# One exponential for two score steps in a fused attention and feed-forward layer

### What does this kernel compute?

```python
# three tiers of heads, 24 heads of 64 in all; lower blocks of the weights are zero
scores = jnp.einsum('bhqd,bhkd->bhqk', Qh, Kh) / jnp.sqrt(jnp.float32(dk))
scores = jnp.where(causal, scores, jnp.float32(-1e+30))
attn = jax.nn.softmax(scores, axis=-1)
out = jnp.einsum('bhqk,bhkd->bhqd', attn, Vh)
...
x = _layernorm(x + attention(x))                      # x is (4, 4096, 2048)
h = silu(x @ w_gate) * (x @ w_up)                     # (4, 4096, 8192)
h = the two largest |h| of each group of four, the rest zero
x = _layernorm(x + h @ w_down)
```

### What does the change do?

The two exponentials of a pair of steps become one, over banks 0 to 3 and 2048 columns. Its result goes to one of two places of 2048 columns, where each step had one of five places of 1024. The semaphore of the exponentials counts pairs: scores of a pair wait for the exponential of the pair before, and masks and values of a step for the exponential of its pair. The exponential waits for the scores of both steps, and for the values of the pair two back.

```diff
         for m in (n, n + 1):
             emit("sc", m)
-            emit("exp", m)
+        emit("exp", n)
...
     def eslot(n):
-        return A(e_o + (n % 5) * 1024, 1024)
+        return A(e_o + (n % 4) * 1024, 1024)
...
         if n >= 2:
-            t.wait_ge(s_exp, n - 1)
+            t.wait_ge(s_exp, n // 2)
...
     def pe_values(t, n):
         u = STEP_UNIT[n]
-        t.wait_ge(s_exp, n + 1)
+        t.wait_ge(s_exp, n // 2 + 1)
...
                 n = k[0]
-                a.wait_ge(s_sc, n + 1)
-                if n >= 5:
-                    a.wait_ge(s_av, n - 4)
-                a.activation(eslot(n), banks(2 * (n % 2), 2), AF.Exp, scale=0.125).then_inc(s_exp, 1)
+                a.wait_ge(s_sc, n + 2)
+                if n >= 4:
+                    a.wait_ge(s_av, n - 2)
+                a.activation(A(e_o + (n % 4) * 1024, 2048), banks(0, 4), AF.Exp, scale=0.125).then_inc(s_exp, 1)
...
-        v.wait_ge(s_exp, n + 1)
+        v.wait_ge(s_exp, n // 2 + 1)
...
-                        t.wait_ge(s_exp, NSTEP)
+                        t.wait_ge(s_exp, NSTEP // 2)
```

### Where does the old version spend its time?

The page is one execution under the profiler, slowest core; times in us unless marked ns, Lnnn a source line. Parts: engine busy times, 40 slices in busy tenths (PEclk is TensorE's granted clock), DMA queues, the critical chain, the costliest instruction groups (busy, mean ns, idle before and its releaser), DMA issues.

```text
span 4339.6 us, 52029 instructions; the slowest of 8 cores (4284.0 to 4339.6 us)
## 1 busy us (share of the span) xinstructions
PE 4221.1 (97%) x20240; PEld 1847.2 (43%) x20240; DVE 1147.5 (26%) x1801; ACT 1035.0 (24%) x1058; POOL 226.8 (5%) x421
## 2 busy tenths in 40 slices
PE   8999999999799989999999999999999999999998
PEld 2334444444333334444444444444444444444443
DVE  3321222223235433222222210002442222220002
ACT  0005777776677840000000000000000000000000
POOL 0000000000000000000000000000000000000000
PEclk8889999999999999999999999999999999999999
DMA  8782423325523325444444444445554444444443
GB/s 145 139 165 62 88 63 82 71 62 127 128 89 106 89 67 95 77 78 75 76 78 77 75 78 73 73 75 120 112 107 78 76 75 78 77 74 76 75 73 107
DMA packets 138827, 384.02 MB, mean 88 GB/s; under 512 B 10736, under 2 KB 59568, under 8 KB 134624
## 3 DMA queue, kind: packets, MB, share of 16 engines
q0 software_dynamic: 70480, 257.19, 35.5%
q1 hardware_dynamic: 68112, 123.51, 8.9%
HBM read 578.94 MB, written 58.88 MB: 147 GB/s over the span
## 4 chain that ended last, share of the span: by engine, by line
PE 92%; ACT 3%; DMA 2%; issue 2%; DVE 1%; POOL 0%; ACTq 0%; SPq 0%; DVEq 0%; POOLq 0%
PE ps L963 41%; PE ps L986 20%; PE ps L626 7%; PE ps L651 5%; PE ps L612 4%; PE ps L647 4%; PE ps L660 3%; ACT ar L682 3%; PE ps L485 1%; PE ps L502 1%; PE ps L478 1%; DMA ar<-w1k 1%; PE ps L471 1%; DMA rspill<-ar 1%; PE ps L1000 1%
## 5 line engine op out<-in xcount | busy, mean ns | idle before, releaser
L963 PE MATMUL ps<-ar 128*128 128x512 bf16 x8192 | 1771.5, 379 | 5.1 <-DVE ar L1031 4.4
L963 PEld LDWEIGHTS ps<-ar 128*128 128x128 bf16 x8192 | 802.0, 98 | 974.4 <-issue 10.2
L986 PE MATMUL ps<-ar 128*128 128x512 bf16 x4096 | 888.9, 379 | 0.0
L682 ACT ACTIVATE ar<-ps 128x1024 bf16<-128x1024 f32 x816 | 786.4, 1022 | 328.5 <-PE ps L612 326.0
L1011 ACT ACTIVATE ar<-ps 128x1024 bf16<-128x1024 f32 x128 | 131.1, 1025 | 2064.8 <-PE ps L963 2064.7
L986 PEld LDWEIGHTS ps<-ar 128*128 128x128 bf16 x4096 | 400.8, 98 | 483.3
L1116 DVE TENSOR_TENSOR ar<-ps,ar 128x1024 bf16<-128x1024 f32 x128 | 156.7, 1224 | 1210.6 <-PE ps L963 1210.6
L626 PE MATMUL ps<-ar 128*65 128x512 bf16 (+3 forms) x1920 | 435.5, 354 | 28.8 <-DVE ar L756 15.7
L612 PE MATMUL ps<-ar 64*128 64x512 bf16 (+3 forms) x1920 | 265.8, 355 | 40.5 <-ACT ar L682 37.6
L626 PEld LDWEIGHTS ps<-ar 128*65 128x65 bf16 x1920 | 201.2, 113 | 206.8 <-issue 63.8
L651 PE MATMUL ps<-ar 128*128 128x512 bf16 x1152 | 286.1, 390 | 1.1 <-DVE ar L540 1.1
(11 more groups left out here) (103 smaller groups left out, 1650.7 us busy)
## 6 DMA issues: line engine op xcount, KB each, us to landing
ar<-wg POOLq DMA_DIRECT2D x128, 512.0 KB, 5.7
ar<-wu POOLq DMA_DIRECT2D x128, 512.0 KB, 5.8
ar<-wd POOLq DMA_DIRECT2D x128, 512.0 KB, 5.8
ar<-xb POOLq DMA_DIRECT2D x17, 2048.0 KB, 20.3
outT<-ar SPq DMA_DIRECT2D x32, 512.0 KB, 3.6
vspill<-ar SPq DMA_DIRECT2D x16, 780.0 KB, 17.0
ar<-vspill SPq DMA_DIRECT2D x12, 1040.0 KB, 10.7
kspill<-ar SPq DMA_DIRECT2D x16, 768.0 KB, 4.3
```

Source lines behind the costliest of these rows:

```text
L682: a.activation(eslot(n), banks(2 * (n % 2), 2), AF.Exp, scale=0.125).then_inc(s_exp, 1)
L963: mm = t.matmul(bank(b + 2 * w + th), wslot(p + w)[:, kc * 128:(kc + 1) * 128], x1f(blk, kc)[:, th * 512:(th + 1) * 512], start=(kc == 0), ...
L986: mm = t.matmul(bank(b + th), wslot(p)[:, kk * 128:(kk + 1) * 128], hslot(blk, k)[:, th * 512:(th + 1) * 512], start=(j == 0 and kk == 0), ...
```

### What were the times without the change?

| What | Value |
|---|---|
| time, median of 3 runs | 4298.71 us (4297.72 to 4419.48) |
| profiled execution: own time; span | 4341.34 us; 4339.6 us |
| PE busy | 4221.1 us, 97% |
| ACT busy | 1035.0 us, 24% |
| exponentials of the scores (line 682) | 816, 1022 ns each, the last starts at 1571.1 us |
| chain that ended last, by engine | PE 92%, ACT 3%, DMA 2% |
| PE in the scores (line 612), idle before them on ACT | 37.6 us |
| core 4, busy in 650 to 800 us | PE 147.5, ACT 105.7 of 150 us |
| core 4, busy in 1300 to 1400 us | PE 91.5, ACT 76.5 of 100 us |

### What happened to the run time?

New time over old: 1.0113, so slower.

The changed kernel is slower by 1.1%: the ratio of its time to that of the kernel before is 1.0113, 95% interval 1.0084 to 1.0143, some 36 to 61 us on 4300. It took 4350.49 and 4353.0 us, against 4297.72, 4298.71 and 4314.17 before. The profiled execution took 4350.49 us, its span is 4348.7 us, and all cores lie between 4337.4 and 4348.7 us.

The account below looks back on a forecast made before the run. The prediction took TensorE to bound attention, busy 92 to 98% of it. A 2.72 us loop was to cost 17 us from about 1080 us and 17 in the tail, +34 in all: 4333 us, range 4306 to 4372.

Parts of the forecast that it names:

- a time within 2%: Whole kernel: time within 2% of before, chance 0.91; faster by over 2% 0.01, slower by over 2% 0.08.
- Both terms of the sum: Attention from about 1080 us: 17 us for some 126 pairs, and 17 us for 33 pairs from 1500 us.
- a third that was put at nothing: Attention from 650 to 800 us: 49 pairs of 3.06 us each leave room for 2.72, no cost.
- The loop's length: Attention, one pair from scores to next scores: least cycle 2.72 us, with 1.81 us for the 2048-column exponential.
- The middle part: Attention from about 1080 us: pairs of 2.59 us take 0.13 us more, some 126 pairs, 17 us.
- The tail: From 1500 us to the last exponential: 33 pairs of 2.2 us go to 2.72, 0.5 each, 17 us.
- The first part: Attention from 650 to 800 us: 49 pairs, 3.06 us each, so 2.72 fits at no cost.
- Nothing removed was on the path: Attention: ScalarE's saved 0.13 us a pair was idle time already, so it gains nothing.
- masks have slack: Attention: masks wait for the pair's exponential but have an iteration's slack.
- The way to no slowdown: Attention: exponential of 1.65 us or less, cycle under 2.59, only part of the tail pays; about 4303 us, no separate chance.
- The other rival: Attention: exponential of 2.0 us, cycle 2.9 us, first part also touched; about 4375 us, no separate chance.

### Why was the prediction right, and where its terms were off?

The main cause, shown: the change turned the scores of a pair of steps, their exponential and the next pair's scores into one serial loop of 2.78 us a pair. Before, the two steps of a pair overlapped, so a pair took what the busiest engine needed: 2.59 us in the middle of attention, set by TensorE, and in its tail 1.97 on average (1.83 and 2.11 by turns), where ScalarE was busy 92% of the time. With only the scores made to wait for both exponentials of the pair before, the time between the first and the last exponential grew by 32.6 us; with only the exponentials made to wait for both steps' scores, by 32.5; with all waits by pairs (and two exponentials still) by 68.3. Merging the two then gave 14.1 us back, which leaves the change's 54.2.

- **Direction and size.** Forecast were 4333 us, +34, the loop as the mechanism, and a time within 2%. Measured were 4350.5 and 4353.0 us, inside the stated 4306 to 4372, and a ratio of 1.0113 (1.0084 to 1.0143); +34 would be 1.0079, just under the interval. The mechanism was right. Both terms of the sum were too small, and a third that was put at nothing was not nothing.
- **The loop's length.** It was put at 2.72 us: 0.76 to the exponential, 1.81 for it, 0.15 back. The first and the last hold (0.76 and 0.14). The exponential takes 1.877 us. The step that was off is the extrapolation of its length from 512 and 1024 columns. It took the 512 columns from an operation that reads and writes SBUF in float32 (630 ns), and the 1024 from the exponential, which reads PSUM (1022 ns), and so got 0.766 ns a column. The same trace has 1024 columns of the first kind, at 1056 ns (core 4, the line below). Like with like, 630 and 1056 ns give 0.832 ns a column; the exponential itself took 0.835 from 1024 to 2048 columns, and 1.45 us for 1536 lies on the same line. Either gives about 1.87 us for 2048, and with it a loop of 2.78. The trace held a second way to it: four exponentials in 3.77 us start 0.92 us apart, so a second one adds 0.92 us, and merging can save only the part of this that does not grow with the columns. It saved 0.06 us (1.94 to 1.88). The Trainium skill, Perfetto Trace Analysis, section Optimizing Scalar/DVE Operations, puts ScalarE's overhead for an operation on PSUM at some 51 ns of engine time, about half of what shows in the profiled duration; the measured 0.06 us agrees. The same section says that grouping into larger operations can improve throughput if the engine is saturated. ScalarE's wait of 318.2 us for scores in 1220 us of attention (core 0, before) shows that it was not, outside the tail; in the tail it was nearly so, but the 0.06 us a pair that grouping gave there was far less than the loop took.

```profile
L1068 ACT ACTIVATE ar<-ar 128x1024 f32<-128x1024 f32 x1 | 1.1, 1056 | 0.0
```

- **The middle part.** Said was 0.13 us more for each of 126 pairs, 17 us. Measured is 0.19 us for the usual pair (2.78 less 2.59), 19.7 us in the 100 pairs numbered 270 to 370. No row stood behind the 126: from 1080 us, where the forecast began to count, to 1500 us core 4 started 283 exponentials, 141 pairs, and not all of them at 2.59 us.
- **The tail.** Said was 0.5 us more for each of 33 pairs (2.72 in place of a mean of 2.2), 17 us. Measured is 25.5 us in 37 pairs, 0.69 each. The loop was applied as if it were the mean distance, but a mean holds the long pairs as well: where ScalarE does the two small operations of a unit's end (it computes the reciprocals of the softmax's sums) a pair takes 4.18 us instead of 4.24, hardly less, and the mean is 2.92. The forecast also began by saying that TensorE bounds all of attention, busy 92 to 98% of it. In the tail before it was busy 63.54 of 80 us, 79% (core 4), and ScalarE set the pace there; the price of the tail did use ScalarE's pace.
- **The first part.** Said was no cost, since a mean pair of 3.06 us leaves room for 2.72. Measured is +5.3 us in 200 pairs. The usual pair there is indeed 2.81 us before and after. But a mean hides two kinds of pairs: at the end of each unit ScalarE falls behind (4.24 us from one pair to the next), and the kernel before caught up with distances of 1.82 and 3.39 us, where the change takes 2.78 and 2.81. Less the 0.06 us that the merged exponential saves, that is 0.31 us a unit, 3.9 us over twelve of them.
- **Nothing removed was on the path.** This held outside the tail: ScalarE's busy time fell by 20.3 us in 816 steps and it waited 80.7 us longer for scores (core 0). In the tail, where ScalarE set the pace, the saved time was on the path before. That masks have slack held as well: TensorE waited 12.6 us for them ahead of the values before and 10.0 after (core 0). So did the fewer places for results: with two places for pairs alone the kernel took 0.9998 of the time before.
- **The rivals.** The way to no slowdown needed an exponential of 1.65 us or less, and 1.877 was measured. With a quarter of the columns left out it lasts 1.45 us, the middle is back at 2.59 us a pair, and the kernel with all the change's waits took 0.9993 (0.9981 to 1.0004) of the time before: for the middle the condition was the right one. The tail still took 9.1 us more, made up by 11.3 us less in the rest, mostly from unit boundaries, where the shorter exponential itself lets ScalarE catch up sooner (3.75 us in place of 4.24). The 4303 us put on this rival were too low by the forecast's own terms: a loop of 2.56 us against a mean of 2.2 costs 0.36 us in each of 33 pairs, 12 us and not 4. The other rival, a loop of 2.9 us and 4375 us, is borne out: with all waits by pairs and two exponentials the loop was 2.84 us, the first 200 pairs took 11.5 us more, and the kernel took 4369.31 to 4374.83 us.

Not settled is how the 4.2 us between pairs 200 and 270 divide. Waits for transfers lie there, and they vary: one distance of two pairs on core 0 was 14.88 us before, 9.17 after and 19.79 with the two places alone, which cost nothing in all. They may take up part of what attention lost ahead of them; this is not shown.

### What carries over to other kernels?

Merging two instructions of an engine saves only the fixed part of one, and it takes away the hand-over in the middle: before it is done, add up the loop from producer to consumer and back (here scores, exponential, next scores) with the buffers that the merge leaves, and compare it with the period of each stage, not with an average over the kernel. Here all four banks became one buffer, and a buffer that is written and read by turns makes the two engines serial, however idle either is: in the tail ScalarE was busy 69% of the time after the change and TensorE 59%. Look apart at the intervals in which an engine catches up after a delay, since the shortest distance that the schedule ever used is what a longer loop takes away first.

### What was not expected of the hardware?

The four-bank exponential is only 0.06 us shorter than two of two banks back to back (1.88 against 1.94 us). Most of an exponential's apparent fixed time overlaps with the next one: single ones show 1.02 us but start 0.92 apart, which hides 0.10 of some 0.17 us (an estimate: 1022 ns less 1024 columns of 0.835 ns).

TensorE's granted clock fell for a moment in the tail of both kernels (before, to 0.50 from 1495 to 1500 us of core 0). Windows of core 0, after: length, busy us and instructions of PE, PEld, DVE, ACT and POOL, granted clock, DMA share, GB/s.

```profile
1500.00:1502.00 2.00, 0.22 (x3) 0.25 (x4) 1.79 (x3) 1.64 (x1) 0.00 (x0) 1.00 0.50 209
1502.00:1505.00 3.00, 1.89 (x12) 0.62 (x8) 1.76 (x4) 1.88 (x1) 0.00 (x0) 0.69 0.14 44
1505.00:1510.00 5.00, 4.67 (x15) 1.34 (x12) 4.17 (x7) 2.92 (x2) 0.00 (x0) 0.50 0.08 26
1510.00:1515.00 5.00, 3.22 (x18) 1.23 (x16) 0.00 (x0) 3.19 (x3) 0.00 (x0) 1.00 0.82 274
```

From 1505 to 1510 us it was 0.50, the 1.2 GHz level; ahead of it TensorE was busy 5.67 of 10 us (1490 to 1500) and 0.22 of 2. The scores of a pair took 1.05 us there in place of 0.62, and the pair 3.21 instead of 2.78. It is small: over the whole tail the clock was 0.94 after and 0.96 before. A slower TensorE lengthens such a loop directly, as the scores are part of it.
